# Attention scores of a graph network: two 128-row products of stacked parts, or three 64-row products per head side by side

## The diff under test

K and Q are kept as a high and a low plane of 128 rows each, head 0 in rows 0 to 63 and head 1 in rows 64 to 127. A score is the sum of three products, high by high, high by low and low by high; the product of the two low parts is no longer computed. The two heads' products of a term follow each other, on different halves of the rows and into different banks. One copy and one subtraction of 128 rows take the place of two or four of each of 64 rows. The TensorE loop over tiles 1 to 4 is written out, and `probs` lies at another address.

```diff
-        k_split = [[at(f"k_split{b}{h}", 36 * b + 12 * h, N, F32R) for h in range(HEADS)] for b in range(LAYERS)]
+        k_hi = [at(f"k_hi{b}", 36 * b, N, F32R) for b in range(LAYERS)]
+        k_lo = [at(f"k_lo{b}", 36 * b + 12, N, F32R) for b in range(LAYERS)]
...
-        q_hi = [at(f"q_hi{h}", 72 + 24 * h, N, F32R) for h in range(HEADS)]
-        q_lo = [at(f"q_lo{h}", 84 + 24 * h, N, F32R) for h in range(HEADS)]
-        probs_all = at("probs", 128, SLOTS * HEADS * TW)
+        q_hi, q_lo = at("q_hi", 72, N, F32R), at("q_lo", 84, N, F32R)
+        probs_all = at("probs", 96, SLOTS * HEADS * TW)
...
             def k_hi_of(b, tau, job):
                 act.wait_ge(side_ready, job + 1)
-                for h in range(HEADS):
-                    copy(k_split[b][h][0:DH, tile(tau)], bank(7)[h * DH:(h + 1) * DH, :]).then_inc(k_hi_kept, 1)
+                copy(k_hi[b][:, tile(tau)], bank(7)).then_inc(k_hi_kept, 1)
 
             def q_hi_of(t, job):
                 act.wait_ge(side_ready, job + 1)
-                for h in range(HEADS):
-                    for z in range(2):
-                        copy(q_hi[h][z * DH:(z + 1) * DH, tile(t)],
-                             bank(7)[h * DH:(h + 1) * DH, :]).then_inc(q_hi_kept, 1)
+                copy(q_hi[:, tile(t)], bank(7)).then_inc(q_hi_kept, 1)
 
...
-                pe.wait_ge(k0_lo, 2 * tau + CREDIT)
+                pe.wait_ge(k0_lo, tau + CREDIT)
...
             def score(b, t, g):
 
                 pe.wait_ge(tanh_done, BLOCKS * (TILES * b + t) + g + 1)
-                for h in range(HEADS):
-                    dst = bank(HEADS * (g % SLOTS) + h)
-                    kb = k_split[b][h][:, g * P:(g + 1) * P]
-                    pe.matmul(dst, kb, q_hi[h][:, tile(t)], start=True, stop=False)
-                    mm = pe.matmul(dst, kb, q_lo[h][:, tile(t)], start=False, stop=True)
+                terms = ((k_hi[b], q_hi), (k_hi[b], q_lo), (k_lo[b], q_hi))
+                for i, (k, q) in enumerate(terms):
+                    for h in range(HEADS):
+                        half = slice(h * DH, (h + 1) * DH)
+                        mm = pe.matmul(bank(HEADS * (g % SLOTS) + h), k[half, g * P:(g + 1) * P],
+                                       q[half, t * TW:(t + 1) * TW], start=(i == 0), stop=(i == len(terms) - 1))
                 mm.then_inc(scores_ready, 1)
 
...
-                        if g == 16 and not isinstance(t, int):
+                        if g == 16 and t < TILES - 1:
                             queries(b, t + 1, f + 3)
-                        if g == 16 and isinstance(t, int) and b == 0:
+                        if g == 16 and t == TILES - 1 and b == 0:
                             queries(1, 0, first_q[1])
...
-                with pe.Fori(1, TILES - 1) as t:
+                for t in range(1, TILES):
                     tile_t(t)
-                tile_t(TILES - 1)
...
             def k_lo_of(b, tau, n):
 
-                for h in range(HEADS):
-                    dve.wait_ge(k_hi_kept, 2 * n + h + 1)
-                    k = k_split[b][h]
-                    ins = sub(k[DH:P, tile(tau)], bank(7)[h * DH:(h + 1) * DH, :], k[0:DH, tile(tau)])
-                ins.then_inc(side_done, 1)
+                dve.wait_ge(k_hi_kept, n + 1)
+                sub(k_lo[b][:, tile(tau)], bank(7), k_hi[b][:, tile(tau)]).then_inc(side_done, 1)
 
...
             def q_lo_of(t, n):
 
-                for h in range(HEADS):
-
-                    dve.wait_ge(q_hi_kept, 4 * n + 2 * h + 2)
-                    for z in range(2):
-                        part = slice(z * DH, (z + 1) * DH)
-                        ins = sub(q_lo[h][part, tile(t)], bank(7)[h * DH:(h + 1) * DH, :], q_hi[h][part, tile(t)])
-                ins.then_inc(side_done, 1)
+                dve.wait_ge(q_hi_kept, n + 1)
+                sub(q_lo[:, tile(t)], bank(7), q_hi[:, tile(t)]).then_inc(side_done, 1)
 
...
```

More of the change, by code:

```diff
@@ L458, in kv0_of @@
                 act.wait_ge(kv_ready, 2 * tau + CREDIT + 1)
-                for h in range(HEADS):
-                    copy(k_split[0][h][0:DH, tile(tau)], bank(7)[h * DH:(h + 1) * DH, :]).then_inc(k0_hi, 1)
+                copy(k_hi[0][:, tile(tau)], bank(7)).then_inc(k0_hi, 1)
                 act.wait_ge(kv_ready, 2 * tau + CREDIT + 2)
@@ L852, in _ @@
             pe.wait_ge(agg_kept, TILES)
-            pe.wait_ge(k0_lo, 2 * (TILES - 1) + CREDIT)
+            pe.wait_ge(k0_lo, TILES - 1 + CREDIT)
             pe.wait_ge(v0_kept, TILES - 1)
@@ L1085, in k0_lo_of @@
             def k0_lo_of(tau):
-                for h in range(HEADS):
-                    dve.wait_ge(k0_hi, 2 * tau + h + 1)
-                    k = k_split[0][h]
-                    sub(k[DH:P, tile(tau)], bank(7)[h * DH:(h + 1) * DH, :], k[0:DH, tile(tau)]).then_inc(k0_lo, 1)
+                dve.wait_ge(k0_hi, tau + 1)
+                sub(k_lo[0][:, tile(tau)], bank(7), k_hi[0][:, tile(tau)]).then_inc(k0_lo, 1)
             for c in range(SPLITS, CHUNKS):
```

## What the kernel has to compute

```python
for b in range(BLOCKS):                      # 2 blocks, HEADS = 2, dh = 64
    q = split_heads(x @ wq[b].T)
    k = split_heads(x @ wk[b].T)
    v = split_heads(x @ wv[b].T)
    score = jnp.tanh(jnp.einsum('hnd,hmd->hnm', q, k))
    att = jnp.einsum('hnm,hmd->hnd', score, v)
    att = att.transpose(1, 0, 2).reshape(N, H)
    x = x + jax.nn.relu(att @ ffn_w[b].T + ffn_b[b])
```

## The kernel as it stood

| what | before |
|---|---|
| time, median of 3 runs | 1437.3 us (1435.91 to 1438.19) |
| span of the profiled execution | 1435.7 us |
| TensorE products busy | 1334.4 us, 93% of the span |
| ScalarE busy | 903.8 us, 63% |
| VectorE busy | 780.8 us, 54% |
| chain that ended last: TensorE | 79% of the span |
| of that, weighing (L798) | 19% |
| of that, scores (L791 and L792) | 11% and 9% |

### One profiled run, no edit

How to read it: one execution, slowest core, us unless ns; L and a number is a source line. 1 busy time by engine, 2 the same in 40 slices (tenths; PEclk the granted TensorE clock), 3 DMA queues, 4 the chain that set the end, 5 groups by cost and what they waited for, 6 DMA issues and landing times.

```text
span 1435.7 us, 17993 instructions
## 1 busy us (share of the span) xinstructions
PE 1334.4 (93%) x5520; PEld 865.8 (60%) x5520; DVE 780.8 (54%) x885; ACT 903.8 (63%) x1080; POOL 194.4 (14%) x251
## 2 busy tenths in 40 slices
PE   8999899999999999999998877667999999999994
PEld 7677654545445455545554655433788778888773
DVE  5777611101111111111111999897888889888994
ACT  3676555555555555555554988762777777777672
POOL 0400000000000000000000358883000000000332
PEclk9999999999999999999999989988999999999997
DMA  7688300000000100000000510015998989999992
GB/s 269 220 280 278 128 0 1 0 0 0 0 0 0 45 0 8 8 0 7 7 8 0 206 27 24 26 53 180 338 327 304 315 308 315 344 334 320 309 318 84
DMA packets 57748, 193.62 MB, mean 135 GB/s; under 512 B 7344, under 2 KB 11184, under 8 KB 57392
## 3 DMA queue, kind: packets, MB, share of 16 engines
q1 hardware_dynamic: 53632, 184.24, 36.8%
q0 software_dynamic: 2784, 6.30, 1.5%
q10 hardware_dynamic: 1296, 2.62, 0.5%
HBM read 189.99 MB, written 3.15 MB: 135 GB/s over the span
## 4 chain that ended last, share of the span: by engine, by line
PE 79%; DVE 8%; POOL 7%; issue 3%; DMA 1%; ACT 1%; SPq 0%; ACTq 0%; DVEq 0%; POOLq 0%
PE ps L798 19%; PE ps L791 11%; PE ps L690 10%; PE ps L692 10%; PE ps L691 10%; PE ps L792 9%; DVE top_i L1289 3%; DVE top_v L1287 3%; POOL gather L369 3%; POOL plane_x L389 1%; PE ps L707 1%; POOL exp_stage L384 1%; PE ps L839 1%; PE ps L807 1%; PE ps L725 1%
## 5 line engine op out<-in xcount | busy, mean ns | idle before, releaser
L513 ACT ACTIVATE probs<-ps 128x1024 f32<-128x1024 f32 x288 | 291.5, 1024 | 266.4 <-PE ps L792 150.4
L417 ACT ACTIVATE hi_cheb<-raw_cheb 128x1024 fp32r<-128x1024 f32 x253 | 266.1, 1059 | 100.5 <-PE ps L692 68.5
L1038 DVE TENSOR_TENSOR lo_cheb<-raw_cheb,hi_cheb 128x1024 fp32r<-128x1024 f32 x253 | 307.5, 1240 | 39.9 <-ACT hi_cheb L417 34.6
L798 PE MATMUL ps<-probs,v_rows 128*64 128x512 f32 x1152 | 276.3, 604 | 0.0
L791 PE MATMUL ps<-q_hi,k_split 128*128 (+1 forms) x576 | 251.0, 436 | 4.2 <-DVE q_lo L1038 4.2
L792 PE MATMUL ps<-q_lo,k_split 128*128 (+1 forms) x576 | 227.8, 395 | 0.0
L791 PEld LDWEIGHTS ps<-q_hi,k_split 128*128 128x128 f32 x576 | 109.1, 189 | 98.8 <-issue 57.8
L798 PEld LDWEIGHTS ps<-probs,v_rows 128*64 128x64 f32 x1152 | 70.9, 136 | 136.5 <-issue 98.0
L792 PEld LDWEIGHTS ps<-q_lo,k_split 128*128 128x128 f32 x576 | 109.4, 190 | 27.3 <-issue 7.7
L690 PE MATMUL ps<-hi_cheb,a_hi 128*128 128x512 f32 x288 | 118.3, 411 | 0.0
L1038 DVE TENSOR_TENSOR q_lo<-ps,q_hi 64x512 f32 (+1 forms) x48 | 33.0, 688 | 148.8 <-ACT q_hi L417 148.3
(11 more groups left out here) (157 smaller groups left out, 1796.2 us busy)
## 6 DMA issues: line engine op xcount, KB each, us to landing
raw_cheb<-in_adj_t SPq DMA_DIRECT2D x264, 512.0 KB, 5.2
raw_front<-in_adj_t SPq DMA_DIRECT2D x72, 512.0 KB, 4.8
adj_kept<-in_adj_t SPq DMA_DIRECT2D x6, 512.0 KB, 9.3
plane_x<-in_x_cols SPq DMA_DIRECT2D x6, 256.0 KB, 5.1
xh<-in_x_rows SPq DMA_DIRECT2D x1, 1536.0 KB, 10.5
plane_x<-in_x_rows ACTq DMA_DIRECT2D x1, 1536.0 KB, 6.6
y_scratch<-y_rows SPq DMA_DIRECT2D x6, 256.0 KB, 2.3
out_rows<-out_stage POOLq DMA_DIRECT2D x6, 256.0 KB, 4.7
```

Of the source, the lines that this page charges most:

```text
L417: return act.activation(dst, src, ACT.Copy)
L513: act.activation(probs[s], ps[:, HEADS * s * TW:HEADS * (s + 1) * TW], ACT.Tanh).then_inc(tanh_done, 1)
L798: mm = pe.matmul(bank(6)[h * DH:(h + 1) * DH, :], v_rows[b][:, g * P + h * DH:g * P + (h + 1) * DH], probs[g % SLOTS][:, h * TW:(h + 1) * TW],
L1038: return dve.tensor_tensor(out=dst, in0=a, in1=b.bitcast(F32), op=ALU.subtract)
```

## Forecast, written ahead of the run

The prediction took TensorE to bound the attention stage. Paired score products were to save 67 us and side products to cost 9 us, about 58 us saved, giving 1379 us, with a range of 1360 to 1404 us.

## Timing with the edit

The edit saved 4.1% of the run time.

The changed kernel takes 1376.69 us (median of 4 runs, 1375.22 to 1378.28), the kernel before, beside it, 1437.74 us. The ratio is 0.9585 with a 95% interval of 0.9569 to 0.9601: 4.15% or about 60 us faster. The profiled spans are 1375.4 and 1435.7 us, 60.3 us apart.

The account below looks back on a forecast made before the run.

Parts of the forecast that it names:

- Two products at once: Score products of the attention stage: two heads' products on different rows run together, six pairs of 0.233 us, 1.40 for 1.86.
- The way to a slower kernel: Score products: row halves run one after the other, 0.94 us more in each of 144 steps, about 1571 us; slower 0.14.
- 0.26 us a pair: Score pairs: two weight loads of about 0.1 us nearly fill 0.233 us and may stretch it; 43 us saved in all.
- the 67 in the sum: Score products in 144 steps: 0.46 us saved per step by running two at once, 67 us in all.
- A further change of the array's shape: About 48 side products (feed, keys, values, queries) between two kinds of product: 0.18 us each may be added, estimated 9 us.
- fewer copies on ScalarE and VectorE lie off the path: Attention stage: fewer copies are off the path, as ScalarE is busy for little over half of the stage.
- the 58 us forecast: Whole kernel: 67 us from paired score products less 9 us for side products, about 58 us saved, 1379 us.

## Looking back

### Why the prediction was right, and what its sum lacked

The prediction was 1379 us in a range of 1360 to 1404 us; 1376.69 us was measured, against 1437.74 us before.

**The main cause.** Two 64-row products on different halves of the rows run at once, a pair every 0.23 us, the pitch of one 128-row product before. Three terms for two heads and two blocks of keys are six pairs where eight 128-row products stood, so a step takes 3.45 us for 3.90, 144 times: 65 us. What is gained is the fourth term, low part by low part, which the stacked 128-row products computed along with the others: with it put back into the changed kernel the time was 1439.99 us, 1.0018 of the kernel before. The row halves by themselves gain nothing; they are what makes three terms cost three quarters of four. The Trainium skill (TensorEngine Tiling (Array Packing), Tiling Modes, Key Properties) states that different tiles of the array can load weights and multiply in parallel, and the trace agrees: two records share each 0.40 us.

**Two products at once was rightly read from the trace of before.** There records of plain float32 products of 512 columns started every 0.43 us, but eight of them in the weighing, two heads on different columns, took 1.86 us. The prediction called these records products; such a product leaves two, so the weighing of a step is four products. Like was compared with like, and the conclusion stands. The prediction carried it from columns to rows. The way to a slower kernel that it named, row halves that do not overlap, 1571 us, came out when it was provoked: with all score products on one half of the rows, their number kept and head 1's scores left out, the kernel took 1577.66 us.

**Weight loads did not stretch the pair.** The prediction left room for 0.26 us a pair, as four loads had taken 0.42 us, about 0.1 us each, and two would nearly fill a pair. That is no price of a single load: a load of the scores is recorded at 0.19 us, before as after. But the two loads of a pair stand together in 0.19 us, and the pitch stayed at 0.23 us: the steps gave 65 us of the 67 in the sum.

**The side products cost what was forecast.** A further change of the array's shape for some 48 side products at 0.18 us was put at 9 us; 49 at 0.19 us, 9 us, were read from the two traces. Issued as two products of 64 columns, the shape of the weighing ahead of them, 32 of them made their steps 4.32 us for 4.52, and the kernel took 1368.98 us. The Trainium skill (TensorEngine Tiling (Array Packing), Tiling Modes, Key Properties) says that a change of the tiling mode drains TensorE; the traces agree in that each further change of shape costs time, 0.19 us here.

**The missed terms.** That "fewer copies on ScalarE and VectorE lie off the path", as the prediction had it, holds for all tiles but the first: there TensorE has nothing else to do, and the first score came 2.61 us after the query product instead of 5.32. Those 2.7 us stood in no term of the sum. Nor did the granted clock: behind that wait it was 0.50 for about 6 us before and about 3 us after, an estimated 1.1 us of the difference. It is no sure part of the gain, as it was 1.00 there with the fourth term put back and the copies as short. With these terms, and 0.7 us by which that query product itself started earlier, the 58 us forecast became 60 us between the spans, though the steps gave 2 us less. That the total came so near is in part luck: what was missed made up for what the steps fell short. The share for which ScalarE was busy, taken over the whole stage, hid this start.

**The written-out loop is only a means.** With the loop written out in the kernel before and nothing else changed, the time was 1437.55 us, ratio 1.0001.

### What to carry to other kernels

When a product has 64 rows to sum over, as here, do not judge it by its own duration: put it on the half of the rows that its partner leaves free, and count pairs. Look for terms that a stacked form computes only because the rows are there. Then count the changes between shapes that the new form adds; a small product can take the shape of its neighbour.

### What the runs showed of the hardware that was not expected

Partners do not have to be neighbours. With head 0's three products ahead of head 1's three, records still started two by two and the time was 1376.53 us. With six ahead of six, head 1's first product started with head 0's third, 0.58 us into the scores, and the kernel took 1470.95 us. So a product on the idle half can start ahead of products on the busy half that stand before it in the program, in these runs ahead of up to three. The Trainium skill (TensorE: Matmul & The Clock Gate, Part 3, The mechanism) has products start and end strictly in the order of the program; these two runs differ from that, and the measurement decides.

A 64-row product on the same half as its neighbour takes the full 0.23 us: with the same number of products the kernel took 1577.66 us when all were on one half (head 1's scores left out) and 1376.69 us on two.
